# A Mamba layer with its convolution as diagonal matmuls, states decayed in place, and fp32 exponent rows

**Trace summary.** How to read it: one execution, slowest core, us unless ns; L and a number is a source line. 1 busy time by engine, 2 the same in 40 slices (tenths; PEclk the granted TensorE clock), 3 DMA queues, 4 the chain that set the end, 5 groups by cost and what they waited for, 6 DMA issues and landing times.

```text
span 2100.5 us, 28484 instructions
## 1 busy us (share of the span) xinstructions
PE 1626.7 (77%) x9380; PEld 822.4 (39%) x9380; DVE 1925.2 (92%) x2932; ACT 1505.6 (72%) x1894; POOL 576.1 (27%) x504
## 2 busy tenths in 40 slices
PE   5788778778877877778777878878778877777764
PEld 3433334443443443334443343444333444343322
DVE  4689999999999999999999999999999999999994
ACT  3777777777777777777777777768678777777650
POOL 4222223232323232223232223233123323132211
PEclk9878999899999899989999989989899999999866
DMA  4777667767766766766776776776777776776760
GB/s 124 180 182 188 172 171 189 184 168 190 187 176 179 187 173 175 186 175 177 187 177 171 186 178 172 188 180 180 178 182 181 186 178 171 176 187 176 184 168 15
DMA packets 109074, 365.76 MB, mean 174 GB/s; under 512 B 10011, under 2 KB 60394, under 8 KB 75776
## 3 DMA queue, kind: packets, MB, share of 16 engines
q1 hardware_dynamic: 105856, 361.84, 67.9%
q0 software_dynamic: 3072, 2.10, 0.6%
HBM read 306.88 MB, written 50.33 MB: 170 GB/s over the span
## 4 chain that ended last, share of the span: by engine, by line
DVE 46%; PE 29%; issue 11%; ACT 7%; DMA 4%; POOL 1%; DVEq 0%; SPq 0%; POOLq 0%; ACTq 0%
DVE g_ps L916 18%; DVE h L930 16%; PE pj L749 8%; PE pj L691 7%; DVE xc L875 6%; PE y_ps L632 5%; PE v_ps L607 5%; ACT dec L454 4%; DMA rt<-ln_rows 3%; DVE dl L885 2%; ACT dec L458 1%; DVE st L848 1%; DMA e<-in_emb,ids_sb 1%; DVE v L968 1%; PE pj L715 1%
## 5 line engine op out<-in xcount | busy, mean ns | idle before, releaser
L930 DVE SCALAR_TENSOR_TENSOR h<-xr,bs,g_ps 128x512 f32<-128x512 f32 x1024 | 720.1, 745 | 18.2
L454 ACT ACTIVATE dec<-v_ps 128x1024 f32<-128x1024 f32 x512 | 524.8, 1025 | 244.2 <-PE v_ps L607 244.1
L916 DVE TENSOR_TENSOR g_ps<-dec,h 128x1024 f32<-128x1024 f32 x512 | 659.1, 1287 | 27.0 <-ACT dec L458 5.1
L458 ACT ACTIVATE dec<-dec 128x1024 f32<-128x1024 f32 x512 | 540.3, 1055 | 0.0
L607 PE MATMUL v_ps<-rt,sel_v 72*128 72x512 bf16 x1024 | 341.8, 418 | 221.9 <-ACT dec L454 184.1
L632 PE MATMUL y_ps<-h,cw 128*32 128x512 f32 x2048 | 304.7, 669 | 201.9 <-DVE h L930 201.6
L607 PEld LDWEIGHTS v_ps<-rt,sel_v 72*128 72x128 bf16 x1024 | 65.5, 98 | 591.3 <-issue 488.6
L691 PE MATMUL pj<-w_eff,xc 128*128 128x512 f32 x512 | 240.4, 614 | 0.0
L383 POOL TENSOR_TENSOR dl<-dl,ln_parts 128x512 f32<-128x512 f32 x64 | 87.3, 1364 | 368.9 <-ACT dl L516 368.9
L875 DVE SCALAR_TENSOR_TENSOR xc<-xi,conv_w_sb,xc 128x256 f32<-128x256 f32 x384 | 187.0, 556 | 0.0
L376 POOL TENSOR_TENSOR ve<-mv,ln_eps 128x2 f32<-128x2 f32 x32 | 33.7, 1055 | 534.1 <-DVE mv L851 534.1
(11 more groups left out here) (101 smaller groups left out, 1939.1 us busy)
## 6 DMA issues: line engine op xcount, KB each, us to landing
xr<-x_rows SPq DMA_DIRECT2D x256, 1024.0 KB, 7.2
ln_rows<-ln_parts SPq DMA_DIRECT2D x64, 384.0 KB, 8.7
rt<-ln_rows SPq DMA_DIRECT2D x256, 96.0 KB
x_rows<-xr_sb SPq DMA_DIRECT2D x64, 256.0 KB, 7.4
xi<-xi SPq DMA_DIRECT2D x31, 384.0 KB, 9.4
out<-e SPq DMA_DIRECT2D x64, 128.0 KB
w_in_sb<-in_w_in SPq DMA_DIRECT2D x1, 1024.0 KB
xr<-in_w_xd_t SPq DMA_DIRECT2D x1, 1024.0 KB, 7.4
```

Source lines behind the costliest of these rows:

```text
L454: act.activation(dec[:, p % DEC_RING, :, :], v_ps[:, :, :], ACT.Exp).then_inc(v_taken, 1)
L458: act.activation(dec[:, p % DEC_RING, :, :], dec[:, p % DEC_RING, :, :], ACT.Exp, scale=-1.0)\
L916: dve.tensor_tensor(g_ps[:, :, :], dec[:, p % DEC_RING, :, :], h[:, s % HALF, 2 * k:2 * k + 2, :], ALU.mult)\
L930: dve.scalar_tensor_tensor(out=h[:, hf, q, :], in0=xr[:, s % RING, q, :], scalar=bs[:, n % 2, step, q:q + 1], in1=g_ps[:, q % 2, :], op0=A ...
```

**Old kernel.**

| | before |
|---|---|
| median of 3 runs | 2101.93 us (2100.67 to 2105.62) |
| the profiled execution | 2102.31 us, span 2100.5 us |
| busy PE (TensorE) | 1626.7 us (77%) |
| busy DVE (VectorE) | 1925.2 us (92%) |
| busy ACT (ScalarE) | 1505.6 us (72%) |
| busy POOL (GpSimd) | 576.1 us (27%) |
| mean granted TensorE clock | 0.894 |

**Computes.**

```python
h = onehot(ids) @ embedding
# mamba layer on layernorm(h)
xz = x @ W_in;  x_inner, z = split(xz, 2)
xp = pad(x_inner, ((0, 0), (D_CONV - 1, 0), (0, 0)))
x_conv = silu(conv_b + sum(xp[:, k:k + L, :] * conv_w[:, k] for k in range(D_CONV)))
delta, B, C = split(x_conv @ W_xproj, [D_INNER, D_INNER + D_STATE])
delta = softplus(delta @ W_dt + b_dt)
A = -exp(A_log)
for t in range(L):
    state = exp(delta_t[:, :, None] * A) * state + B_t[:, None, :] * x_t[:, :, None]
    y_t = sum(state * C_t[:, None, :], -1) + x_t * D
h = h + (y * silu(z)) @ W_out
# feed forward on layernorm(h), activations and weight rounded to an fp6 grid in blocks of 32
h = h + (xq * xs) @ (wq * ws).T + bias
```

**Change tried.**

- The exponent rows are fp32: for each of the four states of a slot, 8 rows of log(delta) and 16 rows of A_log lie in a 32-row group of their own, moved from the on-chip tile ln_sb by four small transfers a slot. The split into three parts, the copy through device memory and the second logarithm are gone. The two exponent matmuls of a pair take 24 rows each instead of 72, in fp32.
- The decay multiplies the state in place in SBUF, and the add takes it from there. The decay waits for TensorE to have summed the old state.
- g_ps is gone; its two banks (c_ps) take the x projection and, after ScalarE has copied that to xi, the convolution: four matmuls for each 128 features, with a diagonal 128 x 128 matrix for each tap. ScalarE applies bias and silu from PSUM, in four pieces.

```diff
-    ROWS_V = PARTS * B8 + PARTS * NS
+    ROWS_V = B8 + NS
...
-        sel_v = sb("sel_v", [ROWS_V, NS, B8], bf16)
+        sel_v = sb("sel_v", [P, NS, B8])
...
-        ln_parts = sb("ln_parts", [P, PARTS, DI], bf16)
+        ln_sb = sb("ln_sb", [P, NT, DI])
...
-        rt = sb("rt", [ROWS_V, RING, Q, DI], bf16)
+        conv_diag = sb("conv_diag", [P, DT, TAPS, P])
+
+        rt = sb("rt", [P, RING, DI])
...
-        g_ps = pb("g_ps", [P, 2, DI])
+        c_ps = [pb(f"c_ps{k}", [P, DI]) for k in range(2)]
...
+        def chain_rows(q):
+            return slice(BLK * q, BLK * q + ROWS_V)
...
-            for r in range(PARTS):
-                sp.dma_start(stage[32 * r:32 * r + NS, DI + DM:SPLIT], a_log_t).then_inc(split_rows, 16)
+            for q in range(Q):
+                sp.dma_start(rt[BLK * q + B8:BLK * q + ROWS_V, :, :],
+                             a_log_t.unsqueeze(1).broadcast_to([NS, RING, DI])).then_inc(a_placed, 16)
...
             def load_ln(s):
                 tile, half = divmod(s, 4)
                 n, j = divmod(tile, NT)
-                sp.wait_ge(ln_stored[j], 16 * (n + 1))
+                sp.wait_ge(ln_done, tile + 1)
                 if s >= RING:
                     sp.wait_ge(v_ready, 2 * (s - RING + 1))
-                rows = ln_rows[tile, :, half * BLK:(half + 1) * BLK, :].rearrange("r (b q) d -> r b (q d)", q=Q)
-                sp.dma_start(rt[0:PARTS * B8, s % RING, :, :].rearrange("p q d -> p (q d)"), rows)\
-                    .then_inc(rt_loaded[s % RING], 16)
+                for q in range(Q):
+                    first = half * BLK + q
+                    sp.dma_start(rt[BLK * q:BLK * q + B8, s % RING, :],
+                                 ln_sb[first:first + Q * (B8 - 1) + 1:Q, j, :]).then_inc(rt_loaded[s % RING], 16)
...
-            def store_ln(n, j):
-                sp.wait_ge(parts_ready, NT * n + j + 1)
-                sp.dma_start(ln_rows[NT * n + j].rearrange("r p d -> p r d"), ln_parts[:, :, :])\
-                    .then_inc(ln_stored[j], 16)
...
-                sp.wait_ge(conv_done, DT * (n + 1))
+                sp.wait_ge(conv_done, 2 * (n + 1))
...
-            def split_ln(n, j):
-                done = NT * n + j
-                pool.wait_ge(ln_done, done + 1)
-                pool.tensor_tensor(dl[:, :], dl[:, :], ln_parts[:, 0, :], ALU.subtract).then_inc(rest1, 1)
-                pool.wait_ge(rest1, done + 1)
-                pool.tensor_copy(ln_parts[:, 1, :], dl[:, :]).then_inc(part2, 1)
-                pool.wait_ge(part2, done + 1)
-                pool.tensor_tensor(ln_parts[:, 2, :], dl[:, :], ln_parts[:, 1, :], ALU.subtract)\
-                    .then_inc(parts_ready, 1)
...
-                act.copy(xi[:, 2 * i:2 * i + 2, HIST:HIST + WT], pj[i][:, :].rearrange("p (d t) -> p d t", d=2))\
+                act.copy(xi[:, 2 * i:2 * i + 2, HIST:HIST + WT], c_ps[i][:, :].rearrange("p (d t) -> p d t", d=2))\
                     .then_inc(xi_copied, 1)
...
-            def last_tap(n, d):
-                if n >= XC_RING and d == 0:
-                    act.wait_ge(u_ready, NT * (n - XC_RING + 1))
-                    act.wait_ge(bc_ready, n - XC_RING + 1)
-                    act.wait_ge(xrow_ready, NT * (n - XC_RING + 1))
-                    act.wait_ge(skip_added, NT * (n - XC_RING + 1))
-                act.activation(xc[:, n % XC_RING, d, :], pj[d // 2][:, (d % 2) * WT:(d % 2 + 1) * WT], ACT.Identity,
-                               bias=conv_b_sb[:, d:d + 1], scale=conv_w_sb[:, d, TAPS - 1:TAPS]).then_inc(tap_done, 1)
...
             def silu_x(n):
-                act.wait_ge(conv_done, DT * (n + 1))
-                act.activation(xc[:, n % XC_RING, :, :], xc[:, n % XC_RING, :, :], ACT.Silu).then_inc(xc_ready, 1)
+                if n >= XC_RING:
+                    act.wait_ge(u_ready, NT * (n - XC_RING + 1))
+                    act.wait_ge(bc_ready, n - XC_RING + 1)
+                    act.wait_ge(xrow_ready, NT * (n - XC_RING + 1))
+                    act.wait_ge(skip_added, NT * (n - XC_RING + 1))
+                for d in range(DT):
+                    act.wait_ge(conv_done, 2 * n + d // 2 + 1)
+                    act.activation(xc[:, n % XC_RING, d, :], c_ps[d // 2][:, (d % 2) * WT:(d % 2 + 1) * WT], ACT.Silu,
+                                   bias=conv_b_sb[:, d:d + 1]).then_inc(xc_ready, 1)
...
             def ln_delta(n, j):
                 tile = NT * n + j
                 act.wait_ge(delta_ready, tile + 1)
-                if j:
-                    act.wait_ge(ln_stored[0], 16 * (n + 1))
-                elif n:
-                    act.wait_ge(ln_stored[1], 16 * n)
-                act.activation(ln_parts[:, 0, :], dl[:, :], ACT.Ln).then_inc(ln_first, 1)
-                act.activation(dl[:, :], dl[:, :], ACT.Ln).then_inc(ln_done, 1)
+                if n:
+                    for r in range(RING):
+                        act.wait_ge(rt_loaded[r], 16 * Q * (tile - NT + 1))
+                act.activation(ln_sb[:, j, :], dl[:, :], ACT.Ln).then_inc(ln_done, 1)
...
-                n = window_at(s, -13)
+                n = window_at(s, -14)
                 if n is not None:
                     for i in range(2):
                         copy_xi(n, i)
-                        last_tap(n, 2 * i)
-                        last_tap(n, 2 * i + 1)
...
             def exponents(p):
                 s, k = divmod(p, 2)
-                pe.wait_ge(rt_loaded[s % RING], 16 * (s // RING + 1))
+                pe.wait_ge(rt_loaded[s % RING], 16 * Q * (s // RING + 1))
                 if p:
                     pe.wait_ge(v_taken, p)
                 else:
                     pe.wait_ge(w_eff_copied, DT)
-                    pe.wait_ge(a_placed, 16 * PARTS)
+                    pe.wait_ge(a_placed, 16 * Q)
                     pe.wait_ge(sel_ready, 1)
                 for i in range(2):
-                    last = pe.matmul(v_ps[:, i, :], sel_v[:, :, :].rearrange("p n b -> p (n b)"),
-                                     rt[:, s % RING, 2 * k + i, :], start=True, stop=True)
+                    rows = chain_rows(2 * k + i)
+                    last = pe.matmul(v_ps[:, i, :], sel_v[rows, :, :].rearrange("p n b -> p (n b)"),
+                                     rt[rows, s % RING, :], start=True, stop=True)
                 last.then_inc(v_ready, 1)
...
             def project_x(n, i):
                 pe.wait_ge(xt_copied, n + 1)
-                if i == 0:
-                    if n:
-                        pe.wait_ge(delta_ready, NT * (n - 1) + 1)
-                    else:
-                        pe.wait_ge(x_weights, 16 * 3)
+                if n:
+                    pe.wait_ge(xc_ready, DT * (n - 1) + 2 * (i + 1))
+                elif i == 0:
+                    pe.wait_ge(x_weights, 16 * 3)
                 for d in range(2):
                     col = (2 * i + d) * P
                     for k in range(KT):
-                        last = pe.matmul(pj[i][:, d * WT:(d + 1) * WT], w_in_sb[:, k, col:col + P], x_t[:, k, :],
+                        last = pe.matmul(c_ps[i][:, d * WT:(d + 1) * WT], w_in_sb[:, k, col:col + P], x_t[:, k, :],
                                          start=(k == 0), stop=(k == KT - 1))
                 last.then_inc(xi_ready, 1)
+
+            def convolve(n, i):
+                pe.wait_ge(xi_copied, 2 * n + i + 1)
+                if n == 0 and i == 0:
+                    pe.wait_ge(conv_weights, DT * TAPS)
+                for d in range(2):
+                    for tap in range(TAPS):
+                        last = pe.matmul(c_ps[i][:, d * WT:(d + 1) * WT], conv_diag[:, 2 * i + d, tap, :],
+                                         xi[:, 2 * i + d, BATCH * tap:BATCH * tap + WT],
+                                         start=(tap == 0), stop=(tap == TAPS - 1))
+                last.then_inc(conv_done, 1)
...
@@ -805,14 +773,21 @@
                 n = window_at(s, -16)
                 if n is not None:
                     turn_x(n)
-                n = window_at(s, -14)
-                if n is not None:
+                n = window_at(s, -15)
+                if n is not None:
+                    project_x(n, 0)
                     project_x(n, 1)
+                n = window_at(s, -13)
+                if n is not None:
+                    convolve(n, 0)
+                n = window_at(s, -11)
+                if n is not None:
+                    convolve(n, 1)
...
-            def convolve(n, d0):
-                for i in range(TAPS - 1):
-                    for d in (d0, d0 + 1):
-                        if i == 0:
-                            dve.wait_ge(tap_done, DT * n + d + 1)
-                        else:
-                            dve.wait_ge(conv_step, 2 * (DT * n + d0) + 2 * (i - 1) + (d - d0) + 1)
-                        dve.scalar_tensor_tensor(out=xc[:, n % XC_RING, d, :], in0=xi[:, d, BATCH * i:BATCH * i + WT],
```

(96 more changed lines are left out.)

**Outcome.** The edit cost 28.1% of the run time.

| | before | after |
|---|---|---|
| median | 2101.3 us | 2692.51 us (2687.64 to 2695.35, 4 runs) |
| ratio to before | | 1.281, 95% interval 1.278 to 1.284 |
| span of the profiled execution | 2100.5 us | 2688.6 us |
| busy PE / DVE / ACT / POOL | 1626.7 / 1925.2 / 1505.6 / 576.1 us | 2364.9 / 1752.0 / 1461.8 / 342.1 us |
| mean granted TensorE clock | 0.894 | 0.841 |

The changed kernel is 28% slower, 591 us. The forecast had 78 us. These are the head of its page, the chain of waits that ended last, and one steady stretch, which answers to the earlier trace rows (columns as there).

What follows compares the result with a forecast made beforehand. VectorE bounded the kernel before, TensorE after: 47.5 + 7.6 + 6.4 = 61.5 us a window, 65 us with 3.5 us of waits. 32 x 65 + 100 = 2180 us, range 2070 to 2330 us.

Steps and rivals of the forecast that it cites:

- 47.5 us of TensorE work: TensorE's busy time in a window of eight slots before the change, read from a steady stretch of 62.5 us.
- the forecast's sum of 61.5 us: TensorE's work per window after the change: 47.5 us existing, 7.6 us convolution taps and 6.4 us exponents.
- the limit passes from VectorE to TensorE: VectorE bounds the kernel before; after the change TensorE bounds it, at 65 us a window.
- VectorE's need: VectorE's time per window without convolution taps and the wait between adds and next decay: about 53 to 54 us.
- TensorE's waits for the states mostly go: In TensorE's window, its waits for VectorE's states were to disappear mostly; no size was given.
- The added work at full clock: New TensorE matmuls per window: 7.6 us for the convolution and 6.4 us more for the fp32 exponents.
- Diagonal taps: Convolution on TensorE: sixteen matmuls of 256 columns a window, four in 1.89 us, 7.6 us in all.
- Exponent pairs: TensorE's 16 pairs a window, 0.60 us each in bf16, were to take about 1.0 us in fp32: +6.4 us.
- row groups overlap: Two fp32 exponent matmuls on separate row groups were assumed to overlap, making a pair about 1.0 us.
- So 3.5 us stay: TensorE's wait per window for ScalarE's first-pair read, 5.8 us before, remains only in three slots of eight.
- keep their sizes: VectorE's decays and adds were to stay as long as before; no change in time was counted.
- The slow case that was named: If row groups don't overlap: pair 1.8 us, window 78 us, kernel about 2600 us; one chance in ten.

**Why the prediction was wrong.**

The main cause of the 591 us: TensorE became the engine that sets the pace, and its order makes it wait for ScalarE in front of the second exponent pair, with independent work standing behind that pair; matmuls at 1.2 GHz follow the longer waits. With nothing changed but TensorE's order, so that projections and half of the convolution stand between the pairs, the kernel took 2203.8 us instead of 2692.5. These 488.7 us are 180 us of waits and 307 us of faster matmuls. The other 102 us of the loss are what is left with most of the waits filled: the added work, on an engine that then has 93% of the span.

The kernel before had such waits (184.1 us) and slow matmuls too, and hid them behind VectorE. The matmuls that the change leaves alone (all but the exponent pairs and the diagonal taps) took 1284.9 us before, 1460.5 us in the changed kernel and 1201.5 us in the better order. So about 83 of the 307 us were slow matmuls that the kernel before had as well.

The sums below are per window, 1/32 of the busy time of the whole page. The forecast took 47.5 us of TensorE work from one steady stretch; on the page's footing it is 1626.7/32 = 50.8 us, and the forecast's sum of 61.5 us is 64.8 us, its 65 us with waits 68.3 us. (32 x 68.3 = 2186 us, about the 2180 us that it had with 100 us for start and tail.)

- **That the limit passes from VectorE to TensorE: right.** The chain of waits lies 79% on TensorE (29% before), and VectorE is busy 65% of the span (92% before). VectorE's need was put at 53 to 54 us a window and was 1752.0/32 = 54.8. That TensorE's waits for the states mostly go held too: 201.6 us before, 6.9 after.
- **The added work at full clock: nearly right.** Diagonal taps were put at 7.6 us a window; they took 237.9/32 = 7.4. Exponent pairs were put at 1.0 us and took 1.13 at full clock, 0.13 x 16 = 2.1 us a window more. That row groups overlap held: 1.13 us for two matmuls that would take 1.80 us one after the other (half of 3.60 us for four). With the waits filled TensorE was busy 2057.7/32 = 64.3 us, against 64.8 forecast, and the time was 2203.8 us against 2180. That these are so near is part luck: the new work took 2.1 us more than the 14.0 forecast, and the untouched matmuls 2.6 us less than before, at the higher clock.
- **"So 3.5 us stay" of the waits: this step failed.** It counted some 1.2 us in each of the three slots without work between the pairs, as if ScalarE always came to read at once. Measured: 271.4/32 = 8.5 us a window, 5.0 us more. One wait alone has 4.24 us, because ScalarE does silu of z and x and two table loads (5.1 us) before it reads; and two slots with only a short matmul group (0.66 us) between the pairs, which the forecast had at nothing, wait 0.86 and 0.63 us. With only the output projection put into the longest wait the kernel took 2493.5 us, 199 us less. ScalarE's block was in the kernel before too, from 995.28 to 999.90, hidden there by a wait for VectorE:

```profile
995.28 1.28 ACT L491 ACT_TABLE_LOAD   x1
...
998.62 1.28 ACT L571 ACT_TABLE_LOAD   x1
998.80 1.06 PE L632 MATMUL y_ps<-h,cw 128*32 128x512 f32 x8 [3.59 <-DVE h L930]
```

- **47.5 us of TensorE work carried over as if at an unchanged clock, and the new work priced at full clock: the larger error.** The granted clock fell from 0.894 to 0.841. The untouched matmuls took 1460.5 us instead of 1284.9, 5.5 us a window more (the delta projection 298.2 instead of 240.4, the projection to B and C 189.3 instead of 131.0); pairs and taps added 17.6 us instead of 14.0. When one wait was put back into the well-ordered kernel, in one slot of eight, it cost 178.7 us: 55.7 us of waiting and 123.4 us of slower matmuls. The trace before had the sign: the output projection took 6.05 us in one place and 513 ns a record on average, against 386 ns with the waits filled.

```profile
1002.42 6.05 PE L749 MATMUL pj<-w_out_sb,yg_t 128*128 128x256 f32 x16
```

- **The two steps together:** 64.8 us busy and 3.5 us of waits became 2364.9/32 = 73.9 and 8.5 us, 82.4 us instead of 68.3; times 32 that is 2637 us, and 52 us of the span of 2688.6 us are TensorE's other idle time.
- **Decays and adds "keep their sizes": right in sum for the changed kernel, by two shifts that cancel.** Adds went from 720.1 to 763.2 us, decays from 659.1 to 622.2. With only the decay made in place the kernel before took 2178.7 us, 77 us more, with adds of 848.1 us: adds that read both operands from SBUF are slowed by GpSimd's work beside them.
- **The slow case that was named, about 2600 us, came near in size and was false in cause:** it needed row groups that do not overlap, and they do.

Neither part alone is the cause: with the convolution back on VectorE the kernel took 2496.8 us, with the bf16 rows back 2335.6 us (in the latter with one decay buffer less), each in a single run. Not tried: a wait without the fall of the clock, so that the 180 and 307 us are told apart by the profile and not by a run; the better order in the kernel before; and the in-place states taken out of the changed kernel, since the convolution has their banks.

**What to carry to other kernels.**

Before work moves to an engine with room, ask what that engine waits for in its order: idle time that cost nothing becomes part of the time, and the order must then be redone, with independent work in front of each wait. Time the waits by what the other engine has queued in front of the releasing instruction, not by that instruction's length. And price TensorE's work at both clock levels: the same matmul in two durations in the trace before means that part of its work already ran at the lower level, which begins to count when TensorE sets the pace.

**What the runs showed of the hardware.**

- TensorE's clock fell to 1.2 GHz around short waits in a busy stream. In the run with one wait put back, TensorE was busy 92% of the span; after a wait of 2.10 us the granted clock was 0.50 for four slices of 2 us and 0.54 in the fifth:

```profile
1238.00:1240.00 2.00, 1.32 (x8) 1.00 0.80 164
1240.00:1242.00 2.00, 0.57 (x2) 0.90 0.05 8
1242.00:1244.00 2.00, 2.00 (x8) 0.50 0.43 74
1244.00:1246.00 2.00, 2.00 (x10) 0.50 0.89 209
1246.00:1248.00 2.00, 2.00 (x6) 0.50 1.03 222
1248.00:1250.00 2.00, 2.00 (x6) 0.50 0.97 197
1250.00:1252.00 2.00, 2.00 (x7) 0.54 0.98 201
1252.00:1254.00 2.00, 2.00 (x10) 1.00 1.02 222
```

  With the waits filled, single waits of 0.2 to 1.1 us were still there, and the granted clock of three stretches of 67 us was 0.97 to 1.00. The length of a wait alone does not tell whether the clock falls: behind the same wait of 1.14 us, with the same work around it, the same 16 records took 3.72 us at a granted clock of 1.00 (from 1236.56) in one window and 5.41 us, with slices down to 0.50, in another (from 1300.40).
- Two fp32 matmuls of 24 rows and 512 columns on separate row groups took 1.13 us at full clock and 2.08 us at half. The Trainium skill, TensorE: Matmul & The Clock Gate, in its part on packing small matmuls, says that matmuls on distinct row groups run concurrently; the trace agrees that they overlap (1.13 us, against 1.80 one after the other).
- A pair of VectorE adds on 128 x 512 took 1.41 us with one operand in PSUM and one in SBUF, also beside GpSimd's work (at 994.56 in the kernel before, where none of the 1024 adds took over 750 ns); with both in SBUF it took 1.42 us alone and 2.54 us beside GpSimd's work, which was slowed as well (the first GpSimd subtraction took 1923 ns on average, against 1364 before). The Trainium skill, SBUF — State Buffer, under "Who interferes with whom", says that a VectorE instruction with two SBUF inputs contends with a GpSimd instruction that reads SBUF; the trace agrees.
